# Value rows from token codes in a transformer layer with routed experts, and expert weights loaded in two parts

### Which function is being tuned?

```python
def reference(x, ...):
    h = einsum('bsk,kh->bsh', concat([pos, nest[nesting(x)], seg[segments(x)]]), W)
    n = (h - mean(h)) / sqrt(var(h) + 1e-5)          # layer norm, no scale or shift
    q, k, v = n @ wq + bq, n @ wk + bk, n @ wv + bv  # 8 heads of 64
    p = softmax(causal(q k^T / 8))
    h = h + (p v) @ wo + bo
    m = layer_norm(h)
    top2, weights = softmax(top_k(m @ router + b, 2))  # 8 experts
    return h + sum over top2 of weight * (W2[e] @ (silu(W1a[e] m + b1a) * (W1b[e] m + b1b)) + b2[e])
```

### What does the change do?

Values no longer come from the normalized rows. Because v = rstd * (centred h) @ wv, and centred h is a table by code plus one by position, a 72 x 512 bf16 table in three parts (v_table) and a 128 x 512 position part (pos_v) are made once; a value is then one matmul of the one-hot rows with the table, and VectorE adds the position part. The deviation rstd is applied by ScalarE to the turned rows as it copies them from PSUM, now both halves of them. The value step moves to the end of each sequence's steps. The first expert weights are split: the high part and the biases still come by DMA, issued by SyncE among the row loads, and ScalarE copies the low part.

```diff
@@ octet_steps
-        steps.append(("value", half + 1, n))
         steps.append(("key", half + 1, n))
+        if octets_done == 0 and k == 0:
+            steps.extend(("value", 0, n) for n in range(GB))
+            steps.append(("onehot", 2))
...
         steps.append(("exp", k, 1))
+        steps.append(("value", half + 1, n))
@@ GpSimd
+                    pool.wait_ge(rstd_ready, LEAD + G + 1)
+                    pool.wait_ge(pTb_ready, LEAD + GB * (G - 1))
+                    carry_wait(pool)
+                    pool.tensor_copy(rstd_now[i % 2][:], rstd[i % 2][:]).then_inc(rstd_put, 1)
+                elif kind == "vsplit":
+                    pool.wait_ge(tab_copied, 6)
+                    link(pool.tensor_tensor(v_full_t, v_full_t, v_rest, ALU.subtract))
...
+                    pool.tensor_copy(v_table[:], v_full_t).then_inc(s_vtable, 1)
@@ SyncE
+            def high_weights(n, j, e):
+
+                sp.wait_ge(actT_ready, LEAD + 2 * (n - WBUFS + 1))
+                carry_wait(sp)
+                sp.dma_start(w1_now[j % WBUFS][:, 0:HIGH].bitcast(F32), w1_parts[:, bass.ds(e, 1), 0:HIGH].bitcast(F32).rearrange("p a c -> p (a c)")).then_inc(w1_in[j % WBUFS], 16)
...
+                for j in range(XBUFS):
+                    load_rows(k, i, j)
+                    high_weights(XBUFS * i + j - 1, (j - 1) % XBUFS, (experts >> (3 * j)) & (EXPERTS - 1))
@@ ScalarE
-                act.dma_start(w1_now[j % WBUFS][:].bitcast(F32), w1_parts[:, bass.ds(e, 1)].bitcast(F32).rearrange("p a c -> p (a c)")).then_inc(w1_in[j % WBUFS], 16)
+                nc.scalar.copy(w1_now[j % WBUFS][:, HIGH:W1ROW], w1_parts[:, bass.ds(e, 1), HIGH:W1ROW].bitcast(F32).rearrange("p a c -> p (a c)")).then_inc(low_ready, 1)
...
-                elif kind == "value":
-                    G, par, j = 2 * o + i, i % 2, st[2]
-                    act.wait_ge(v_full, LEAD + GB * G + j + 1)
-                    act.wait_ge(mix_full, LEAD + GB * (G - 2) + j + 1)
-                    nc.scalar.copy(v[par][:, j], ps[:, VALUE]).then_inc(v_ready, 1)
+                elif kind == "vtable":
+                    act.wait_ge(tab_full, 3)
+                    nc.scalar.copy(v_full_t, ps[0:CODES, QUERY]).then_inc(tab_copied, 1)
...
-                    nc.scalar.copy(probsT[:, 0:4], ps[:, PROBST]).then_inc(pTa_ready, 1)
+                    nc.scalar.activation(probsT[:, 0:4], ps[:, PROBST].rearrange("p (n k) -> p n k", n=4), ACT.Identity,
+                                         scale=rstd_now[gp][:, j:j + 1]).then_inc(pTa_ready, 1)
+                    act.wait_ge(pTb_full, LEAD + b + 1)
+                    nc.scalar.activation(probsT[:, 4:8], ps[:, PROBST + 1].rearrange("p (n k) -> p n k", n=4), ACT.Identity,
+                                         scale=rstd_now[gp][:, j:j + 1]).then_inc(pTb_ready, 1)
@@ VectorE
-                elif kind == "probsT":
-                    dve.wait_ge(pTb_full, LEAD + b + 1)
-                    dve.wait_ge(mix_full, LEAD + b)
-                    V.tensor_copy(probsT[:, 4:8], ps[:, PROBST + 1].rearrange("p (n k) -> p n k", n=4)).then_inc(pTb_ready, 1)
+                elif kind == "value":
+                    j = st[2]
+                    dve.wait_ge(tab_copied, 5)
+                    dve.wait_ge(v_full, LEAD + GB * G + j + 1)
+                    dve.wait_ge(mix_full, LEAD + GB * (G - 2) + j + 1)
+                    V.tensor_tensor(v[par][:, j], ps[:, VALUE], pos_v[:], ALU.add).then_inc(v_ready, 1)
@@ TensorE
-                    three(ps[:, VALUE], xT_hi[par][:, cols], xT_lo[par][:, cols], w_hi[:, 2], w_lo[:, 2]).then_inc(v_full, 1)
+                    T.matmul(ps[:, VALUE], onehot[par][:, j * S:(j + 1) * S], v_table[:], start=True, stop=True).then_inc(v_full, 1)
+                elif kind == "vtable":
+                    pe.wait_ge(tab_copied, 2)
+                    T.matmul(ps[0:CODES, QUERY], tabT_c[:, 0:CODES], w_raw[:, 2], start=True, stop=True).then_inc(tab_full, 1)
+                    T.matmul(ps[:, KEY], tabT_c[:, CODES:CODES + S], w_raw[:, 2], start=True, stop=True).then_inc(tab_full, 1)
...
+                pe.wait_ge(low_ready, LEAD + n + 1)
```

More of the change, by code:

```diff
@@ L31 @@
 GOES_TO = (TARGET, TOKEN)
-W1ROW = 2 * FC1 + 4
+HIGH = FC1 + 4
+W1ROW = HIGH + FC1
 TOPK = 2
@@ L130, in final_steps @@
         if k < GB:
-            steps += [("value", 1, k), ("key", 1, k)]
+            steps.append(("key", 1, k))
         steps += [("probsT", k - 1), ("project", k - 2), ("exp", k, 0), ("mix", k - 1)]
         steps += [*FINAL[k][0], ("scale0", k), *FINAL[k][1], ("exp", k, 1)]
+        if k < GB:
+            steps.append(("value", 1, k))
     steps += [("scale1", OB - 1), ("probsT", OB - 1), ("project", OB - 2), ("mix", OB - 1), ("project", OB - 1)]
@@ L140, in first_steps @@
 def first_steps():
-    steps = [(w, 0) for w in ("onehot", "split", "embed", "embed_r", "stats", "rstd")] + [("onehot", 1)]
+    steps = [(w, 0) for w in ("onehot", "split", "embed", "embed_r", "vtable", "stats", "rstd")] + [("onehot", 1)]
     steps += [("norm", 0), ("normT", 0), ("embed", 1), ("embed_r", 1), ("xlo", 0), ("bias", 0)]
-    behind = ((("stats", 1), ("rstd", 1)), (("norm", 1), ("normT", 1)), (("xlo", 1),), (("onehot", 2), ("residual", 0)))
+    behind = ((("stats", 1), ("rstd", 1)), (("norm", 1), ("normT", 1)), (("xlo", 1),), (("residual", 0),))
     for n in range(PAIRS):
-        steps += [(w, 0, n) for w in ("query", "value", "key")] + [*behind[n]]
-    return steps
+        steps += [(w, 0, n) for w in ("query", "key")] + [*behind[n]]
+    return steps + [("vsplit", 0)]
 def build(nc, a, out, codes_dram, xs, spare, nseq):
@@ L180, in build @@
         part_code = sb("part_code", [CODES, 1])
-        part_mask = sb("part_mask", [CODES, PARTS])
+        part_mask = sb("part_mask", [CODES, PARTS + 1])
         small = sb("small", [CODES, 4])
@@ L186, in build @@
         code_table = sb("code_table", [CODES, D2], BF16)
-        w_hi = sb("w_hi", [128, 3, HEADS * HD], F32R)
-        w_lo = sb("w_lo", [128, 3, HEADS * HD], F32R)
+        w_hi = sb("w_hi", [128, 2, HEADS * HD], F32R)
+        w_lo = sb("w_lo", [128, 2, HEADS * HD], F32R)
+        pos_v = sb("pos_v", [S, HEADS * HD]); v_table = sb("v_table", [CODES, HEADS * HD], BF16)
         bias_qk = sb("bias_qk", [128, 2, PAIRS])
@@ L197, in build @@
         code_rows = [sb(f"code_rows{i}", [CODES, GB * S], BF16) for i in range(2)]
-        onehot = sb("onehot", [CODES, GB * S], BF16)
+        onehot = [sb(f"onehot{i}", [CODES, GB * S], BF16) for i in range(2)]
         h = [sb(f"h{i}", [S, GB, D2]) for i in range(2)]
         stats = sb("stats", [S, GB, 6]); moments = sb("moments", [S, GB, 2])
-        var_eps = sb("var_eps", [S, GB]); rstd = sb("rstd", [S, GB]); minus_half = sb("minus_half", [S, GB])
+        var_eps = sb("var_eps", [S, GB]); rstd = [sb(f"rstd{i}", [S, GB]) for i in range(2)]; rstd_now = [sb(f"rstd_now{i}", [S, GB]) for i in range(2)]; minus_half = sb("minus_half", [S, GB])
         normed = sb("normed", [S, GB, D])
@@ L227, in build @@
         bias_oT = scratch(1, 128, 1); bias_oTs = scratch(1, 128, S)
+        tabT = scratch(1, 128, CODES + S); tabT_c = scratch(1, 128, CODES + S)
         masked = [sb(f"masked{i}", [S, HEADS, S]) for i in range(2)]
+        v_full_t = masked[1][0:CODES].rearrange("p n k -> p (n k)")[:, 0:HEADS * HD]
+        v_rest, v_part = [masked[1][0:CODES].rearrange("p n k -> p (n k)")[:, HEADS * HD:].bitcast(BF16)[:, n * HEADS * HD:(n + 1) * HEADS * HD] for n in range(2)]
         neg_max = [sb(f"neg_max{i}", [S, 2, 4]) for i in range(2)]
@@ L276, in build @@
         w1_now = [sb(f"w1_now{i}", [D, W1ROW], F32R) for i in range(WBUFS)]
-        b1_now = [w1_now[i][:, 2 * FC1:W1ROW].bitcast(F32) for i in range(WBUFS)]
+        b1_now = [w1_now[i][:, FC1:HIGH].bitcast(F32) for i in range(WBUFS)]
         pad_rows = sb("pad_rows", [S, 2, 2, ROW])
@@ L448, in _, with turn @@
             turns = PH // XBUFS
[L449 to L463, removed]
+            def turn(k, i):
+                experts = sp.value_load(table_s[0:1, bass.ds(i, 1)], min_val=0, max_val=EXPERTS ** XBUFS - 1)
+                for j in range(XBUFS):
+                    load_rows(k, i, j)
+                    high_weights(XBUFS * i + j - 1, (j - 1) % XBUFS, (experts >> (3 * j)) & (EXPERTS - 1))
@@ new lines, in _ @@
+            sp.wait_ge(s_trash, 16 * 16)
+            sp.wait_ge(s_b1, 16)
+            sp.wait_ge(s_w1hi, EXPERTS)
+            sp.wait_ge(table_ready, LEAD + 1)
+            for n in range(WBUFS):
+                high_weights(n, n, expert_at(n))
+            for par in range(2):
+                sp.wait_ge(scattered[par][0], SW_LEAD + 16 * GB * octets)
+            for j in range(XBUFS):
+                load_rows(0, 0, j)
+                if j > WBUFS:
+                    high_weights(j - 1, j - 1, expert_at(j - 1))
@@ new lines, in _ @@
+            sp.wait_ge(experts_ready, LEAD + 1)
+            with sp.Fori(1, turns) as i:
```

(128 more changed lines are left out.)

21 lines of the change are left out of this document (11 added, 10 removed).

### What does the profiler show before the change?

How to read it: one execution, slowest core, us unless ns; L and a number is a source line. 1 busy time by engine, 2 the same in 40 slices (tenths; PEclk the granted TensorE clock), 3 DMA queues, 4 the chain that set the end, 5 groups by cost and what they waited for, 6 DMA issues and landing times.

```text
span 1366.8 us, 45776 instructions
## 1 busy us (share of the span) xinstructions
PE 1220.1 (89%) x12992; PEld 1062.2 (78%) x12993; DVE 1117.5 (82%) x4099; ACT 986.1 (72%) x3346; POOL 879.7 (64%) x1179
## 2 busy tenths in 40 slices
PE   5899999999999999999999999663899997899995
PEld 4777777777777777777777778553899987899995
DVE  6678988888888888888888888655888886888885
ACT  2888888898888888888988888632455554455553
POOL 5235766666676667667666766665666765677775
PEclk9999999999999999999999999976999999999998
DMA  5240110111111111101110110115899998899994
GB/s 178 95 168 30 44 45 33 49 50 34 37 49 47 33 39 49 45 33 46 43 43 33 51 48 33 49 59 199 293 322 339 346 332 283 289 338 348 337 347 166
DMA packets 95041, 184.62 MB, mean 135 GB/s; under 512 B 18236, under 2 KB 42500, under 8 KB 94852
## 3 DMA queue, kind: packets, MB, share of 16 engines
q1 hardware_dynamic: 54404, 63.45, 15.2%
q10 hardware_dynamic: 20736, 75.80, 14.8%
q0 software_dynamic: 19840, 44.62, 9.2%
HBM read 46.45 MB, written 53.18 MB: 73 GB/s over the span
## 4 chain that ended last, share of the span: by engine, by line
PE 34%; issue 18%; DVE 13%; ACT 13%; POOL 11%; DMA 7%; SPq 2%; POOLq 1%; DVEq 0%; ACTq 0%
ACT probs L719 7%; PE ps L1283 6%; PE ps L1296 5%; PE ps L1336 4%; PE ps L1174 4%; DMA v<-xs 3%; PE ps L1175 3%; PE ps L1176 3%; POOL residual L574 3%; PE ps L1266 3%; ACT v L711 3%; PE ps L1271 2%; ACT qT L702 2%; POOL xs L599 2%; POOL rows_f L584 2%
## 5 line engine op out<-in xcount | busy, mean ns | idle before, releaser
L719 ACT ACTIVATE probs<-masked,neg_max 128x128 f32<-128x128 f32 (+1 forms) x1024 | 371.3, 367 | 2.3 <-DVE neg_max L901 2.1
L599 POOL DMA_INDIRECT xs<-normed,row x256 | 257.8, 1007 | 74.0 <-issue 71.8
L558 POOL TENSOR_TENSOR probs<-probs,inv_sums 128x384 f32<-128x384 f32 x128 | 106.8, 834 | 170.3 <-DVE inv_sums L848 169.3
L719 ACT ACTIVATION_READ_ACCUMULATOR probs<-masked,neg_max 128x1 f32 x1024 | 195.4, 191 | 0.0
L1174 PE MATMUL ps<-xT_hi,w_now 128*128 128x256 f32 x576 | 179.0, 311 | 17.7 <-DVE xT_lo L1064 8.8
L678 ACT ACTIVATE masked<-ps,w_now 128x256 f32<-128x256 f32 x288 | 120.7, 470 | 73.5 <-PE ps L1176 66.7
L1283 PE MATMUL ps<-probsT,v 128*64 128x128 f32 x2048 | 142.7, 281 | 26.8 <-DVE probsT L906 25.3
L1175 PE MATMUL ps<-xT_lo,w_now 128*128 128x256 f32 x576 | 163.1, 283 | 0.0
L1176 PE MATMUL ps<-xT_hi,w_now 128*128 128x256 f32 x576 | 162.9, 283 | 0.0
L1093 DVE SCALAR_TENSOR_TENSOR probsT<-ps,w_now,masked 128x256 f32<-128x256 f32 x288 | 126.0, 479 | 43.7 <-PE ps L1176 27.9
L1336 PE MATMUL ps<-w,probsT 128*128 x1152 | 152.3, 275 | 3.1 <-DVE probsT L1093 3.1
(11 more groups left out here) (213 smaller groups left out, 3202.7 us busy)
## 6 DMA issues: line engine op xcount, KB each, us to landing
w_now<-w_parts ACTq DMA_DIRECT2D x144, 514.0 KB
v<-xs SPq DMA_DIRECT2D x102, 260.0 KB
kT<-xs SPq DMA_DIRECT2D x34, 260.0 KB
xs<-pad_rows SPq DMA_DIRECT2D x16, 520.0 KB, 2.9
normed<-h SPq DMA_DIRECT2D x32, 256.0 KB, 2.6
xs<-normed,row POOLq DMA_INDIRECT x256, 2.3
w_parts<-in_w SPq DMA_DIRECT2D x1, 2048.0 KB, 9.0
xs<-probs,v POOLq DMA_INDIRECT x108
```

Of the source, the lines that this page charges most:

```text
L599: pool.indirect_dma_start((xs[0], xs_parts)[k], bass.IndirectOffsetOnAxis(ap=row[par][:, k, j:j + 1].bitcast(U32), axis=0), normed2[par][: ...
L719: ins = nc.scalar.activation(probs_p[par][:, half, slots[n]], masked_p[par][:, half, slots[n]], ACT.Exp, bias=neg_max[par][:, half, n:n + ...
```

### How fast was the old version?

| | |
|---|---|
| time, median of three runs | 1373.51 us (1367.25 to 1374.49) |
| the profiled execution: time, span | 1368.63 us, 1366.8 us |
| busy in the span: PE, PE weight load | 1220.1 us (89%), 1062.2 us (78%) |
| VectorE, ScalarE, GpSimd | 1117.5 (82%), 986.1 (72%), 879.7 us (64%) |
| chain that ended last, largest shares | PE 34%, issue 18%, VectorE 13%, ScalarE 13%, GpSimd 11%, DMA 7% |
| DMA issue of the first expert weights | w_now<-w_parts, ScalarE's queue, 144 times 514.0 KB |

### What did the forecast say?

The prediction took PE to bound the attention before the change and ScalarE after it. 1373.5 us, less 40 in the attention and 6 in the experts, plus 5 in the opening, gave about 1333 us, range 1302 to 1368.

### What happened to the run time?

The kernel now needs 0.77% more time.

The kernel after the change takes 1382.01 us (median of 10 runs, 1380.02 to 1383.70) against 1370.88 us before (10 runs, 1367.25 to 1377.21): a ratio of 1.0077, 95% interval 1.0061 to 1.0093. It is slower by 11 us, under 1% and clear of the noise; 1333 us had been forecast, and the time lies above the range.

What follows compares the result with a forecast made beforehand.

Steps and rivals of the forecast that it cites:

- the forecast gain of 40 us in the attention: Attention: a sequence takes about 6.45 us in place of 6.76, 0.31 less; 128 of them give 40 us.
- The step that failed first: Attention: PE sets the pace, 785.71 of 840.00 us busy; two value matmuls fewer take 0.46 us off PE per sequence.
- The second step: Attention, VectorE: gives up a 0.686 us copy of half the turned rows for an addition of the same shape, about even.
- The third: Attention: ScalarE becomes the limit at 6.1 or 6.2 us per sequence, with 0.2 to 0.3 us of waits left.
- The rival named in the prediction: Attention: ScalarE's waits stay, both halves passing it in turn; 0.2 us per sequence, 26 us, for 1399 us; slower 0.10.
- The expert stage: Expert stage: halved weight transfers relieve DMA, but PE has only 20 us of idle time to give; 6 us gained.
- The opening: Opening: the table work runs one after another and costs about 5 us.

### Why was the prediction wrong?

The main cause of the outcome: the change put a new wait on VectorE. Its one-hot step for a later group now waits for the last of four value products, 32.3 us of idle time in 30 waits, on the path that sets the length of a sequence. With that step alone moved to the end of its sequence, and all the work kept, the kernel took 1358.42 us in place of 1382.01, and the attention was as long as before the change (809.0 against 808.5 us, where the change had 833.1). The gain lies in the one sequence of each four that follows the step: it took 6.85 us in place of 7.64, and the other three stayed within 0.01 us. That is the loss; that the forecast gain of 40 us in the attention did not come has the reasons that follow.

The step that failed first: that PE sets the pace in the attention, because it was the busiest there (785.71 of 840.00 us), and that 0.46 us less of PE work per sequence would therefore shorten it. With two of the three value matmuls left out of the kernel before, and nothing else touched, PE's busy time in the stretch fell to 730.17 us, 0.45 us less per sequence, about what had been counted, and the kernel took 1370.05 us against 1370.90: the saving is worth nothing there. What set the length, by the starts in the trace, was a path round the engines. Here is the chain of work that ended last in the kernel before, window from 534 to 548 us (start, length, what):

```profile
535.18 0.55 ACT v L711
535.78 0.26 PE ps L1201 x4
536.03 0.49 PE ps L1266 x4
536.53 0.44 PE ps L1271 x4
536.96 0.93 PE ps L1296 x8
537.89 1.05 PE ps L1283 x16
538.97 0.07 ACT mixedT L739
539.45 1.28 ACT probs L719 x7
540.99 0.42 ACT qT L702
541.47 0.58 ACT v L711
```

ScalarE's copy of a value frees the PSUM bank that PE's next product needs (L1201); behind that product stand PE's transposes (L1266, L1271), the projection (L1296) and the mixing (L1283); ScalarE copies the mixed rows and comes, through exponentials and the query, to its next value copy. The value product lay beside this path. In one sequence of four VectorE was on the path too: its copy of the turned rows stood behind a wait for GpSimd (10.7 us in 19 waits from 300 to 800 us), and PE's mixing waited for the copy, 15.4 us. With the copy on ScalarE that wait is gone. The mixing before, and after with the one-hot step moved:

```profile
L1283 PE MATMUL ps<-probsT,v 128*64 128x128 f32 x1184 | 81.0, 278 | 16.2 <-DVE probsT L906 15.4
L1380 PE MATMUL ps<-probsT,v 128*64 128x128 f32 x1184 | 81.0, 278 | 0.8
```

The trace had a sign: ScalarE waited 41.6 us for the mixing, and PE's mixing 15.4 us for VectorE's copy; each waited for another in turn. The Trainium skill's page Perfetto Trace Analysis, section Identifying the Most-Contended Engine, says to optimize the engine with the highest occupancy first, but to judge PE's headroom by other measures, the busy share of its weight loads among them. That share was 77% here (647.66 of 840.00 us), below the 87% of ScalarE (730.58 us), and the run with one matmul agrees with this caution: PE, the fullest by busy time, was not the limit.

The second step: that VectorE comes out about even, 0.686 us of copying against an addition of the same size. The sizes were right (684 ns). The place was not: the copy had stood ahead of VectorE's wait for PE's projection, and the addition stands ahead of the mask. VectorE's wait for the projection went from 12.9 us in 74 sequences to 39.6 in 72, so 0.38 us of the 0.69 that it gave up in each became waiting; the mask starts at 2.24 us into a sequence where it started at 1.56 (2.04 with the one-hot step moved). With the addition cut to an eighth of its columns, the other columns of the values left as they were, the kernel took 1364.48 us, 17.5 less; with the one-hot step moved as well, 1347.65 us.

The third: that ScalarE becomes the limit at 6.1 to 6.2 us, with 0.2 to 0.3 us of waits left in a sequence. Its load was sized right: it is busy 744.72 of 840 us, 6.14 us in a sequence of 6.93, and each half of the turned rows takes 685 ns. The waits were not: 0.79 us are left, and ScalarE waits for PE's transposes (27.8 us for the second half alone, in 72 sequences). The rival named in the prediction, ScalarE's two halves one after the other for 1399 us, had the direction, and with 26 us nearly the size of what the attention lost (24.6), but not the cause, so the nearness is luck: with only VectorE's one-hot step moved, and ScalarE's load the same, the attention was back at its old length.

The expert stage was right in kind and too small: 6 us were counted for PE's idle time; the split of the weights alone took the kernel from 1370.90 to 1358.93 us, 12 us, and the DMA share in that stage fell from 0.95 to 0.79. The opening was put at 5 us and cost 1.4 up to the ninth sequence.

In sum: 12 us gained by the split, some 24 lost to the one-hot wait, and the rest of the value change worth nothing: 1358.42 us without that wait is what the split alone gives. That equality is a balance, not the old state. Without the wait, the first sequence of each four is 0.55 us shorter than before the change, and the three others are 0.30, 0.14 and 0.12 us longer. The trace suggests where both come from: PE's mixing no longer waits for VectorE's copy, a wait that fell in that first sequence, and the addition delays the mask in all four (cutting it to an eighth takes off another 10.8 us). No run takes these gains and costs apart, so this part is not shown. Nor was the one-hot step moved in the kernel before the change, or a third one-hot buffer tried.

### What carries over to other kernels?

Where engines walk fixed orders with semaphores, the fullest engine need not be the limit: follow one item round the engines once, and ask of each saved piece of work whether anyone waits for its end; leaving the piece out in a trial run, with the rest as it is, shows what its end is worth there. When a tile gets a second reader, look for the step that overwrites it: it inherits a wait for the last reader, and where that step stands in its engine's order decides what the wait costs. Work moved between engines is not even because it is equally long; it has to land in a gap as good as the one it leaves.

### What did the runs show of the hardware?

With the short addition, VectorE's scaling of half 1 took 0.56 to 0.58 us in 67 sequences from 200 to 800 us, and 1.26 to 1.91 us in the other 21, which are just those in which GpSimd's scaling of half 0 ran at the same time. In each of the 21 VectorE's operation ended 0.42 to 0.43 us after GpSimd's, whichever of the two began first in the records. VectorE and GpSimd of that kernel in order of time, start and length; the last row is one of the 67:

```profile
300.39 1.90 DVE L994 TENSOR_TENSOR probs<-probs,inv_sums 128x384 f32<-128x384 f32 x1
301.02 0.84 POOL L606 TENSOR_TENSOR probs<-probs,inv_sums 128x384 f32<-128x384 f32 x1
```

```profile
517.38 0.56 DVE L994 TENSOR_TENSOR probs<-probs,inv_sums 128x384 f32<-128x384 f32 x1
```

The Trainium skill's page SBUF — State Buffer, section Summary: rules for kernel authors, states that of a VectorE operation with two SBUF inputs and a GpSimd operation that reads SBUF, the second to issue is blocked until the first is through. The rows agree that one waits for the other: it was VectorE's each time, and GpSimd's 0.84 us is its length elsewhere too. In the row with 1.90 us VectorE's operation began 0.63 us ahead of GpSimd's in the records, so the rows do not bear out that the second waits.

With the value step in its old place PE had long waits, and its granted clock from 60 to 900 us was 0.88 on average, between its levels of 1.2 and 2.4 GHz, where it was 0.99 before; a projection matmul then took 380 ns in the records, against 279. The stretch, and the group from 300 to 800 us, of that kernel:

```profile
60.00:900.00 840.00, 645.30 (x6864) 523.15 (x6863) 530.95 (x2116) 569.19 (x1986) 390.82 (x590) 0.88 0.11 37
```

```profile
L1390 PE MATMUL ps<-w_o,mixedT 128*128 128x136 f32 x432 | 91.8, 380 | 0.0
```
